# Edge blocks of a graph layer: one wide VectorE product and one wide comparison, each split in four

### Which function is being tuned?

```python
feats = jnp.einsum('nd,hdo->hno', x, Ws) + bs[:, None, :]
score = a_s[:, src] + a_d[:, dst] + aw_e[:, None] * elem[None, :] + ab[:, None]
w = jnp.exp(-jax.nn.relu(score / 20.0))
dst_f = feats[:, dst]
seg = lambda vals: jax.ops.segment_sum(vals, src, num_segments=N)
pooled = jax.vmap(lambda wi, fi: seg(wi[:, None] * fi))(w, dst_f)
row_sum = jax.vmap(lambda wi: seg(wi))(w)
out = pooled / row_sum[:, :, None]
```

### Which lines change?

The product of `weigh` on a tile of 128 x 1024 becomes four products on 128 x 256, one for each set of 128 edges. The comparison of `one_hot`, a tensor_tensor on 128 x 500 whose second operand is the row number broadcast along the columns, becomes four tensor_scalar on 128 x 125, whose scalar is the row number of each partition. The semaphore is incremented by the last of the four.

```diff
             def weigh(j):
                 g = g_of(j)
-                gf = g[:, :, 0:HG * DG].rearrange("p t (h o) -> p t h o", h=HG)
                 e.wait_ge(w_exp, j + 1)
-                e.tensor_tensor(gf, gf, bc(g[:, :, HG * DG:ROW].unsqueeze(3), [P, TE, HG, DG]), ALU.mult)\
-                    .then_inc(p_set, 1)
+                for i in range(TE):
+                    gf = g[:, i, 0:HG * DG].rearrange("p (h o) -> p h o", h=HG)
+                    o = e.tensor_tensor(gf, gf, bc(g[:, i, HG * DG:ROW].unsqueeze(2), [P, HG, DG]), ALU.mult)
+                o.then_inc(p_set, 1)
 
             def one_hot(j):
-                e.tensor_tensor(oh_ring[j % NO].rearrange("p (t r) -> p t r", t=TE),
-                                bc(iota_row[:, :].unsqueeze(1), [P, TE, R]),
-                                bc(row[:, TE * j:TE * j + TE].unsqueeze(2), [P, TE, R]), ALU.is_equal).then_inc(oh_set, 1)
+                for i in range(TE):
+                    o = e.tensor_scalar(oh_ring[j % NO][:, i * R:(i + 1) * R], iota_row[:, :],
+                                        row[:, TE * j + i:TE * j + i + 1], None, ALU.is_equal)
+                o.then_inc(oh_set, 1)
```

### What does the profiler show before the change?

How to read it: one execution, slowest core, us unless ns; L and a number is a source line. 1 busy time by engine, 2 the same in 40 slices (tenths; PEclk the granted TensorE clock), 3 DMA queues, 4 the chain that set the end, 5 groups by cost and what they waited for, 6 DMA issues and landing times.

```text
span 3366.2 us, 43959 instructions
## 1 busy us (share of the span) xinstructions
PE 3168.3 (94%) x13869; PEld 2301.3 (68%) x13869; DVE 2352.1 (70%) x6155; ACT 1182.0 (35%) x2124; POOL 2055.0 (61%) x1776
## 2 busy tenths in 40 slices
PE   7888999999899999989989999998999999989989
PEld 6665666677767777766767776676777676756567
DVE  7998889854535455454588887887777676769951
ACT  3443233333333333333333343342453434322220
POOL 3340377777777777777547777775777777701100
PEclk9999999999999999999999999999999999989999
DMA  3422122222322222232245555555555555422225
GB/s 118 144 90 96 34 43 51 40 51 45 90 42 47 46 51 51 40 88 39 76 130 157 146 147 143 140 150 164 156 158 156 162 152 162 126 72 74 83 93 180
DMA packets 226182, 339.26 MB, mean 101 GB/s; under 512 B 51501, under 2 KB 179755, under 8 KB 225702
## 3 DMA queue, kind: packets, MB, share of 16 engines
q0 software_dynamic: 67840, 119.33, 17.0%
q1 hardware_dynamic: 119502, 162.08, 14.8%
q10 hardware_dynamic: 38616, 55.04, 5.2%
HBM read 248.16 MB, written 87.29 MB: 100 GB/s over the span
## 4 chain that ended last, share of the span: by engine, by line
PE 58%; DVE 20%; POOL 11%; issue 5%; DMA 3%; ACT 1%; DVEq 1%; SPq 0%; ACTq 0%
PE bank_v L1820 15%; PE bank_a L1807 14%; POOL arena L807 11%; PE bank_e L1862 6%; PE bank_v L1752 4%; PE bank_a L1724 3%; PE bank_v L1712 3%; PE bank_v L1795 3%; PE bank_a L1646 3%; PE bank_v L1970 3%; DMA arena<-gather_table,arena 2%; DVE st L1083 1%; PE bank_a L1703 1%; DVE h L1110 1%; DVE qst L1376 1%
## 5 line engine op out<-in xcount | busy, mean ns | idle before, releaser
L849 POOL DMA_INDIRECT edge_records<-acc x800 | 971.4, 1214 | 404.1 <-issue 404.1
L807 POOL DMA_INDIRECT arena<-gather_table,arena x880 | 950.8, 1080 | 339.9 <-issue 260.5
L1820 PE MATMUL bank_v<-W_sb,gT 128*125 128x256 f32 x3200 | 733.3, 381 | 5.6 <-ACT gT L884 3.6
L1807 PE MATMUL bank_a<-hT,W_sb 128*128 128x500 f32 (+1 forms) x1664 | 711.3, 576 | 5.0 <-ACT gT L884 3.6
L1820 PEld LDWEIGHTS bank_v<-W_sb,gT 128*125 128x125 f32 x3200 | 597.6, 189 | 99.5 <-ACT gT L884 7.3
L1807 PEld LDWEIGHTS bank_a<-hT,W_sb 128*128 128x128 f32 x1664 | 317.5, 193 | 311.2 <-issue 290.8
L1862 PE MATMUL bank_e<-arena 128*125 128x260 f32 x1760 | 445.9, 397 | 0.0
L884 ACT ACTIVATE gT<-bank_a,cols 128x500 f32<-128x500 f32 (+1 forms) x416 | 272.8, 661 | 399.3 <-PE bank_a L1807 398.3
L1862 PEld LDWEIGHTS bank_e<-arena 128*125 128x125 f32 x1760 | 316.1, 189 | 44.3 <-issue 1.4
L884 ACT ACTIVATE hT<-bank_a,cols 128x500 f32<-128x500 f32 (+1 forms) x208 | 144.8, 747 | 460.2 <-PE bank_a L1646 443.0
L1242 DVE TENSOR_TENSOR arena<-arena 128x1024 f32<-128x1024 f32 x220 | 268.4, 1220 | 0.0
(11 more groups left out here) (292 smaller groups left out, 4357.7 us busy)
## 6 DMA issues: line engine op xcount, KB each, us to landing
residual<-xs SPq DMA_DIRECT2D x60, 500.0 KB
xs<-residual SPq DMA_DIRECT2D x58, 500.0 KB
arena<-edge_rows ACTq DMA_DIRECT2D x220, 125.0 KB
queries<-qT_out SPq DMA_DIRECT2D x48, 500.0 KB, 3.7
qT_in<-queries ACTq DMA_DIRECT2D x39, 500.0 KB
arena<-gather_table,arena POOLq DMA_INDIRECT x880, 3.9
edge_records<-acc POOLq DMA_INDIRECT x800
slice_weights<-arena SPq DMA_DIRECT2D x12, 1000.0 KB, 5.0
```

The costliest lines, as they stand in the source:

```text
L807: e.indirect_dma_start(g_of(j)[:, i, :], None, table_d, bass.IndirectOffsetOnAxis(ap=node[:, TE * j + i:TE * j + i + 1].bitcast(I32), axis ...
L849: e.indirect_dma_start(rec_d, bass.IndirectOffsetOnAxis(ap=pos_i[:, f:f + 1], axis=0), r3[:, f, :], None).then_inc(d_rec, 16)
L1807: o = e.matmul(b[:, 0:n], W[:, k, f * P:(f + 1) * P], hv[:, k, 0:n], start=k == 0, stop=k == KC - 1)
L1820: o = e.matmul(b[0:R, i % 2 * D:(i % 2 + 1) * D], gv[:, f, i * R:(i + 1) * R], W2_sb[:, f * D:(f + 1) * D], start=f == 0, stop=f == FB - 1)
```

### What were the times without the change?

| | before |
|---|---|
| median of 3 runs | 3369.55 us (3369.3 to 3370.77) |
| the profiled execution, its time | 3367.94 us |
| its span in the profile | 3366.2 us |
| TensorE busy | 3168.3 us (94%) |
| VectorE busy | 2352.1 us (70%) |
| ScalarE busy | 1182.0 us (35%) |
| GpSimd busy | 2055.0 us (61%) |
| mean granted TensorE clock | 0.979 |

### Faster or slower?

Run time went down by 0.84%.

The changed kernel takes 3339.56 us (median of 8 runs, 3336.8 to 3345.14), the kernel before 3369.43 us beside it (8 runs, 3363.51 to 3371.47). The ratio is 0.9916, with a 95% interval of 0.9905 to 0.9927: 28 us, or 0.84%, faster. The profiled execution took 3344.26 us, its span is 3342.5 us, and the mean granted TensorE clock is 0.979, as before.

What follows compares the result with a forecast made beforehand. The prediction took TensorE to bound the edge stage, though not alone, with GpSimd nearly full. Minus 23 us of waits plus 6 us for added instructions made minus 17 us: 3353 us, range 3328 to 3378.

Steps and rivals of the forecast that it cites:

- GpSimd's gathers, held by VectorE, stand behind TensorE's waits: Edge stage: VectorE's products and comparisons stretch GpSimd's 880 gathers by about 120 us; TensorE waits 45.9 us for late accumulation.
- The comparison, no longer taking two SBUF tensors, gives GpSimd 42 us back: Edge stage's comparison: its 147 us on VectorE should stop holding GpSimd, about 42 us less GpSimd time.
- The shorter products may let a gather in between: Edge stage's split product: GpSimd's gathers might run between the shorter VectorE products; no size was given.
- The pace falls from 5.5 to 5.3 us per block: GpSimd in the edge stage: its time per block was to fall from 5.5 to about 5.3 us.
- Half of TensorE's 46 us of waits go, minus 23: Edge stage: half of TensorE's 46 us of waits for VectorE's accumulation were to go, minus 23 us.
- The added instructions cost 33 to 55 us of VectorE, 6 us of the time: VectorE in 220 edge blocks: 0.15 to 0.25 us more each, nearly all beside TensorE; about 6 us on 38 late blocks.
- Slower by 20 us, if the gathers are not shortened and VectorE delays the accumulation: Rival for the edge stage: unshortened gathers, accumulation delayed on most tight blocks, plus 20 us, 3390 us; chance of slower 0.16.

### Why was the prediction right, and where its reason was not?

The main cause of the gain: in the kernel before, a gather that GpSimd issued while VectorE's product of 1024 columns ran was held, on average to 1.26 us instead of 0.96 beside neither product nor comparison: it waited until the product ended and finished 0.82 us after it. GpSimd issues four gathers for each of the 220 edge blocks and was nearly full, so the rows came late, VectorE waited for them (121 us) and TensorE for VectorE's accumulation (46 us). With the product in four, a gather beside it takes 1.03 us, and TensorE's wait is 28 us. That change alone, without the comparison, takes 3334.49 us against 3364.76, ratio 0.9908 (0.9888 to 0.9928), as much as the whole change (0.9916, 0.9905 to 0.9927).

Point by point:

- *GpSimd's gathers, held by VectorE, stand behind TensorE's waits.* Right, and shown from both sides. In the changed kernel, TensorE's wait for the accumulation fell from 45.9 to 29.7 us and VectorE's for gathered rows from 121.0 to 18.3. (The second alone proves little: with the comparison alone split it fell to 72.0 us without a gain, because VectorE had more work of its own; TensorE's wait stayed at 44.2.) When GpSimd alone was given more work in the changed kernel (a memset of 160 columns per block), the ratio went from 0.9916 to 0.9952; with a longer memset in the kernel with only the product split, nearly all of the gain was gone (0.9989, 0.9975 to 1.0003). The memsets left VectorE's busy time as it was, within 3 us.
- *The comparison, no longer taking two SBUF tensors, gives GpSimd 42 us back.* Wrong, and this is the step that failed, though the time came out within the range. With the comparison alone split, the gathers went from 950.8 to 947.6 us and the time not at all (ratio 1.0001, 0.9990 to 1.0011). Nor did the loss of the second SBUF tensor matter much by itself: as four tensor_tensor with two SBUF inputs the comparison gave 1.0006 (0.9997 to 1.0016), and a gather beside it took 0.99 us against 0.97 beside tensor_scalar. The step shared some 120 us of hold out between product and comparison by their busy time, 42 us to the comparison. Over all gathers of the same trace, some 83 us of hold (time above 0.945 us) lie on those beside the product alone and 20 us on those beside the comparison alone: the comparison had half of what it was given. And of that only a few us came off the sum, since gathers elsewhere, beside the product above all, got longer.
- *The shorter products may let a gather in between.* This stood in the prediction without a size, and it carries the result: 44 us less of gathers with the product in four, 26 us with the product in two.
- *The pace falls from 5.5 to 5.3 us per block.* Near in the number, by luck: 42 us over 220 blocks are 0.19 us, and the comparison was to give them. Measured were 5.55 to 5.26, 0.29 us, for both parts together; the product alone gave 0.19 (5.36), the comparison alone 0.02.
- *Half of TensorE's 46 us of waits go, minus 23.* A third less came: 16 us of those waits, 16.3 of all idle time in the stage. Another 6.3 us came as less busy time of TensorE in that stage, which the prediction had not; what it is was not settled.
- *The added instructions cost 33 to 55 us of VectorE, 6 us of the time.* Too small, then too large. VectorE's busy time rose by 76.5 us. The four products cost 1.43 us together instead of 1.22, the four comparisons 0.88 instead of 0.67, so 0.42 us per block and not 0.15 to 0.25. But in the time, the 44 us that the comparison adds by itself cannot be seen (1.0001).
- *Slower by 20 us, if the gathers are not shortened and VectorE delays the accumulation.* Its condition was met by the comparison alone, where the gathers kept their time and VectorE got 44 us more work; the time stayed. So VectorE had that much to spare in the kernel before.

The sum was minus 17 us and the measured difference minus 28 us: the direction and the engine were right, the instruction credited with it was the wrong one of the two. That the sum came near is partly luck: too much was asked of the waits and of the added instructions, and the 6.3 us of busy time were not in it.

"SBUF — State Buffer" of the Trainium skill, section "Who interferes with whom", says that GpSimd shares a pair of SBUF ports with VectorE, taken as a lock for a whole instruction. This case agrees as far as it goes: a held gather ended 0.80 to 0.84 us after the end of the product, in 177 of 196 cases, and the hold grows with the length of the instruction, 1.03, 1.11 and 1.26 us for a gather beside products of 256, 512 and 1024 columns. The same section has a tensor_tensor with both inputs in SBUF contend with GpSimd's reads of SBUF, and infers that it does not hold up the descriptors of a DMA issued by GpSimd, as it takes only the read side. Here it does hold up GpSimd's DMA instruction: one that began with 0.89 us of the product left took 0.76 us more than its 0.95. Such a gather also reads its row numbers from SBUF, so the two statements need not conflict; no run here separates that read from the descriptors, or shows which port it is.

Left open: why the comparison's split saves 25 us of gathers when the product is split too (906.5 to 881.3) and only 3 when it is not. By the instruction that ran 0.125 us into each gather, only 8 of the 25 us lie on gathers beside a comparison, and no run has the split product with the comparison as four tensor_tensor, which would tell width from kind there.

And GpSimd's pace is not the whole account. A pace of 5.26 us (the change) gives no more time than one of 5.43 (the product in two halves): both have the ratio 0.9916. The changed kernel with the memset has 5.39 and is slower, 0.9952. With the product in two, VectorE has 65 us less work than in those two kernels, so its load may weigh beside the pace, but no run isolates it. Among kernels with nearly the same VectorE work the pace does order the times: 5.26 and 5.39 give 0.9916 and 0.9952 at about 2430 us of VectorE time, 5.36, 5.49 and 5.53 give 0.9908, 0.9989 and 1.0001 at about 2390 to 2397.

### What carries over to other kernels?

When GpSimd issues indirect DMAs and is nearly full, look for DMA instructions that take longer than their median and see which VectorE instruction runs at the time, and whether they end a fixed time after it: a wide product of SBUF operands can be cut into pieces, and even two halves were enough here (ratio 0.9916 for 11 us more VectorE time). Cut the instruction that the held ones lie beside, not all of its kind: the comparison's split cost VectorE 44 us and moved nothing. Judge by the wait of the engine that bounds the stage: VectorE's wait for rows fell by 49 us with the comparison alone split, with no gain. To learn whether an engine sets the pace, give that engine a little idle work and measure its net effect on the pace, since a memset that was busy for 0.26 us added only 0.13 us to it.

### What did the runs show of the hardware?

- A gather of GpSimd took 0.95 us alone, and 1.26 us on average beside an fp32 tensor_tensor of 128 x 1024 in SBUF; 1.11 beside two of 512 columns and 1.03 beside four of 256. The gathers of over 1.5 us went from 86 to 7 with the product in two halves.
- In the kernel before, 177 of 196 gathers that met a running product of 128 x 1024 ended 0.80 to 0.84 us after its end, and the other 19, which had begun within 0.05 us of the product's start, were not held; 60 of 65 were held beside the comparison of 128 x 500. Beside the accumulation, a tensor_tensor with one operand in PSUM, none of 111 was held, and none of 959 in all eight traces together.
- Four comparisons of 125 columns cost VectorE the same as tensor_scalar with a scalar per partition (0.88 us) and as tensor_tensor (0.86 us).
- Cutting one VectorE product into more pieces cost about 0.07 us for each piece added: 1.22 us for one product of 1024 columns, 1.29 for two halves, 1.43 for four quarters.
